# The first z product of the first batch group, computed in two column ranges

**Profiler page.** The page is one execution under the profiler, slowest core; times in us unless marked ns, Lnnn a source line. Parts: engine busy times, 40 slices in busy tenths (PEclk is TensorE's granted clock), DMA queues, the critical chain, the costliest instruction groups (busy, mean ns, idle before and its releaser), DMA issues.

```text
span 636.9 us, 12984 instructions
## 1 busy us (share of the span) xinstructions
PE 611.7 (96%) x3743; PEld 474.7 (75%) x3743; DVE 455.8 (72%) x1303; ACT 411.3 (65%) x987; POOL 128.3 (20%) x122
## 2 busy tenths in 40 slices
PE   8999999999999999999999898999999999999997
PEld 6688987899878998788997666666666666666664
DVE  6766453555545456363342699999999999999995
ACT  6344332523546225462132689999999999999995
POOL 6331253022520134301133500010000000000000
PEclk9999999999999999999999998999999999999999
DMA  3010200311444113340117899888888888888831
GB/s 120 18 51 16 67 18 1 116 33 34 166 149 149 32 33 117 140 160 12 34 59 240 172 356 344 182 192 184 189 184 185 185 185 184 184 187 184 187 94 41
DMA packets 48804, 82.58 MB, mean 130 GB/s; under 512 B 5120, under 2 KB 13952, under 8 KB 48640
## 3 DMA queue, kind: packets, MB, share of 16 engines
q1 hardware_dynamic: 48336, 82.07, 48.4%
q10 hardware_dynamic: 432, 0.07, 0.1%
HBM read 52.76 MB, written 29.36 MB: 129 GB/s over the span
## 4 chain that ended last, share of the span: by engine, by line
PE 59%; ACT 29%; issue 8%; DVE 2%; DMA 1%; ACTq 0%; DVEq 0%
ACT v L1625 19%; ACT p_t L1611 8%; PE ps_v L108 6%; PE ps_v L110 6%; PE ps_v L109 6%; PE ps_u L108 5%; PE ps_u L110 5%; PE ps_u L109 5%; PE ps_z L1300 5%; PE ps_z L1305 5%; PE ps_z L1301 4%; PE ps_p L567 3%; PE ps_k L89 1%; PE ps_t L89 1%; PE ps_s L1659 1%
## 5 line engine op out<-in xcount | busy, mean ns | idle before, releaser
L1625 ACT ACTIVATE v<-v,low 128x512 f32<-128x512 f32 x256 | 183.9, 732 | 0.2 <-DVE low L1645 0.2
L1645 DVE CUSTOM_DVE_ANT_0 v<-ps_s,pL 128x512 f32<-128x512 f32 x256 | 167.4, 682 | 4.8 <-issue 2.3
L89 PEld LDWEIGHTS ps_t<-ident,v_raw 128*128 128x128 f32 x1024 | 112.8, 141 | 44.0 <-ACT p_t L1611 10.5
L89 PE MATMUL ps_t<-ident,v_raw 128*128 128x128 f32 x1024 | 122.3, 243 | 13.1 <-ACT p_t L1611 10.9
L1659 PE MATMUL ps_s<-pL,pH 128*128 128x512 f32 x256 | 123.0, 481 | 2.6 <-DVE low L1645 1.3
L1673 DVE COPY p_t<-ps_t 128x512 f32<-128x512 f32 x128 | 87.9, 687 | 1.5 <-PE ps_t L89 1.5
L1611 ACT ACTIVATE p_t<-ps_t 128x512 f32<-128x512 f32 x128 | 76.3, 596 | 1.4 <-PE ps_t L89 1.2
L1659 PEld LDWEIGHTS ps_s<-pL,pH 128*128 128x128 f32 x256 | 48.2, 189 | 31.1 <-DVE low L1645 17.4
L1596 POOL TENSOR_TENSOR o_n<-o_n,x 128x512 f32<-128x512 f32 x15 | 19.4, 1291 | 251.9 <-DVE o_n L1684 251.9
L1133 DVE TENSOR_TENSOR ut<-ps_u,ut 128x512 fp32r<-128x512 f32 x44 | 30.4, 690 | 51.4 <-ACT ut L982 51.4
L108 PE MATMUL ps_v<-rH,ut 128*128 128x384 f32 x192 | 64.9, 338 | 0.0
(11 more groups left out here) (258 smaller groups left out, 1070.3 us busy)
## 6 DMA issues: line engine op xcount, KB each, us to landing
pH<-qk_dram SPq DMA_DIRECT2D x64, 256.0 KB, 6.8
pL<-qk_dram SPq DMA_DIRECT2D x64, 256.0 KB, 7.7
qk_dram<-qk SPq DMA_DIRECT2D x12, 512.0 KB, 3.3
x_ln<-in_x SPq DMA_DIRECT2D x16, 256.0 KB, 2.9
x_res<-in_x SPq DMA_DIRECT2D x16, 256.0 KB, 2.7
x_dram<-v SPq DMA_DIRECT2D x16, 256.0 KB, 3.1
v_sb<-v_dram SPq DMA_DIRECT2D x16, 256.0 KB, 9.4
x<-x_dram SPq DMA_DIRECT2D x16, 256.0 KB, 5.4
```

Of the source, the lines that this page charges most:

```text
L89: return pe.transpose(out.bitcast(F32R), raw, ident[:, :])
L1625: act.activation(s_ring[:, n % RING, :], s_ring[:, n % RING, :], ACT.Exp, bias=low[:, n:n + 1], scale=-1.0, accum_out=lsum[par][:, n:n + 1 ...
L1645: dve.tensor_tensor_reduce(s_ring[:, n % RING, :], ps_s[S_BANK[n]][:, :], mask[:, n // HEADS, :], -SCALE, 3.0e38, ALU.add, ALU.min, low[:, ...
```

**Timings so far.**

| | before |
|---|---|
| median of three runs | 638.56 us (638.47 to 639.58) |
| the profiled execution, its time | 638.66 us |
| the profiled execution, its span | 636.9 us |
| TensorE busy | 611.7 us (96%) |
| VectorE busy | 455.8 us (72%) |
| ScalarE busy | 411.3 us (65%) |
| GpSimd busy | 128.3 us (20%) |
| mean granted TensorE clock | 0.994 of full speed |
| TensorE idle before L1300, waiting for ScalarE's `v_h` of L1089 | 1.3 us, once |

**Reference program.**

```python
h = jnp.maximum(_layernorm(x), 0.0)              # x: (16, 512, 128)
def euler_step(h, _):                            # inside _L0_gnn_ref, 8 times
    ax = jnp.einsum('nm,bmd->bnd', adj_mx, h)
    f = alph * 0.5 * (ax - h) + h @ w_eff - h + x0
    return (h + dt * f, None)
...
x = x + _L0_gnn_ref(h, adj, ...)
h = jnp.maximum(_layernorm(x), 0.0)
# _L1_gnn_ref: q, k, v from h @ W, four heads of 32, mask where adj == 0
attn = jax.nn.softmax(scores, axis=-1)
out = jnp.einsum('bhij,bhjd->bhid', attn, v)
x = x + out                                      # heads put side by side
```

**Modification.** The z product of row tile 0 in group 0 leaves `cube` and goes to a new function. It runs twelve matmuls on the 384 columns of batches 0 to 2, waiting for three batches of `v2_h` and `v2_l`, and then twelve on the 128 columns of batch 3, waiting for the fourth. All other z products and all y products stay as they are.

```diff
+        def first_cube():
+
+            high, low = (keep[part][2] for part in ("pH", "pL"))
+            for lo, hi in ((0, GB - 1), (GB - 1, GB)):
+                out = ps_z[0][:, lo * D:hi * D]
+
+                def part(tile, m):
+                    return tile[:, m, lo:hi, :].rearrange("p b d -> p (b d)")
+
+                wait(pe, v2h_done, hi)
+                for m in range(T):
+                    pe.matmul(out, high[:, m, 0:128], part(v2_h, m), start=(m == 0), stop=False)
+                    pe.matmul(out, low[:, m, 0:128], part(v2_h, m), start=False, stop=False)
+                wait(pe, v2l_done, hi)
+                for m in range(T):
+                    mm = pe.matmul(out, high[:, m, 0:128], part(v2_l, m), start=False, stop=(m == T - 1))
+            return mm
+
         def z_step(g, t):
+            if isinstance(g, int) and (g, t) == (0, 0):
+                first_cube().then_inc(z_mm, 1)
+                return
             if t < 2:
```

**Effect.** Change in run time: -0.14%.

| | before | after |
|---|---|---|
| median time, 22 runs each | 638.99 us (638.44 to 640.1) | 638.31 us (637.43 to 639.09) |
| after / before | | 0.9986, 95% interval 0.998 to 0.9992 |
| the profiled execution, its time | 638.66 us | 639.08 us |
| the profiled execution, its span | 636.9 us | 637.2 us |
| last v product to second z product, starts | 4.55 us | 3.57 us |

A forecast was written before the change was run, and what follows sets the result against it. TensorE bounds the kernel where the change acts, with one hole: from 90.72, 2.04 us to 92.76 and 1.45 to 94.21 start the second z product 0.9 us earlier, giving 637.7 us, range 636.9 to 639.0.

The forecast's parts named there:

- The cost of the 384-column part: First z product of group 0: twelve 384-column matmuls at 0.17 us fill TensorE's hole, 2.04 us, ending at 92.76.
- The cost of the 128-column part: First z product, batch 3: twelve 128-column matmuls at an estimated 0.12 us each, 1.45 us, ending at 94.21.
- the forecast of 0.9 us at the second z product: Group 0 on TensorE: the second z product, at 95.10 us before, starts 0.9 us earlier after the change.
- The strongest counter-case: Batch 3's twelve narrow matmuls cost 0.24 us each, 2.9 us, to 95.66; kernel 639.1 us; no chance of its own given.
- the pace of the transposes: Batch 3's 128-column matmuls at 0.075 us: product waits for low part, ends about 93.86, gaining 1.24 us; no chance given.
- its 2.90 us for twelve: First z product before the change: twelve 512-column matmuls at 0.24 us, 2.90 of the 4.38 us between the hole's start and the second z product.
- That GpSimd's low part of batch 3 is no wait: First z product: GpSimd's low part ends at 93.51 us, before the eight high matmuls end at 93.7.
- That nearly all reaches the end, since TensorE stays the bound: Rest of the groups: TensorE stays the bound, so nearly all of the 0.9 us reaches the end, 637.7 us.

**Why the prediction was right.**

**The cause.** In the kernel before, TensorE stood idle once in the groups: from the end of group 0's last v product to the moment at which ScalarE had rounded batch 3's slab (1.31 us idle, 1.48 by the pace of the stream; below, the hole). After the change the first z product's 384 columns of batches 0 to 2 run there, and the second z product starts 3.57 us after the last v product's start where it was 4.55: 0.98 us earlier. That lead is still there when the attention begins (287.06 against 288.08 us), and the medians differ by 0.68 us, ratio 0.9986 (0.998 to 0.9992).

**That the hole is worth filling, and nothing else gives the gain: shown.** With the same split but both ranges waiting for batch 3, the second z product came 0.59 us later than before and the kernel took 639.51 us against 638.83 of the kernel before on the same chip. With 0.93 us of useless matmuls in the hole the time stayed (638.93 against 638.83); the same matmuls one product later cost 0.2%.

**The cost of the 384-column part, 2.04 us forecast: 2.12 measured.** The forecast took the pace of the v products, rounded to 0.17 us; it is 0.177.

**The cost of the 128-column part, 1.45 us forecast: 1.28 measured.** No matmul of that width and format was in the profile, so 0.12 us each was pieced together from the transposes' 0.075 and the difference of two weight loads' durations, 0.048. Measured was 0.107 to 0.111. The argument holds, that the pace of so narrow a matmul goes with its weight load: with half of the weight columns the load's duration fell from 0.19 to 0.14 us and the pace to 0.06, while 64 instead of 128 data columns left it at 0.111. The two parts were off in opposite directions, by 0.08 and 0.17 us, so the forecast of 0.9 us at the second z product came nearer to the measured 0.98 than its terms did. The strongest counter-case, 0.24 us for a narrow matmul, which would have made the kernel slower, did not occur; nor did the pace of the transposes. Some of the forecast's figures don't follow from its rows: the pace of 512 columns is 0.233 us, as its 2.90 us for twelve hold a slower first one; 12 x 0.12 is 1.44 and not 1.45; and at the transposes' pace the product would have ended at 93.81 (93.51 + 4 x 0.075) and not 93.86. The forecast doesn't hang on them.

The Trainium skill (TensorE: Matmul & The Clock Gate, section "LDWEIGHTS (loading the stationary operand)") has a weight load take its columns divided by 1.2 in ns. By that 128 columns give an estimate of 107 ns and 64 columns 53. The measured pace comes near to both, 107 to 111 and 60 ns; the duration that the traces give a load does not, 190 and 140 ns. The transposes here, with 128 weight columns too, go at 75 ns, under the page's figure; the measurements decide.

**That GpSimd's low part of batch 3 is no wait: held, narrowly.** It ended at 93.76 us and was wanted at 93.92. With two halves of 256 columns it did become a wait of 0.16 us, and that version gained no more at the second z product (3.59 us).

**That nearly all reaches the end, since TensorE stays the bound: held up to the attention.** The lead was 0.98 us at the second z product and 1.02 at the attention's first exponential. At the end there are only the times, 0.68 us in medians with an interval of 0.5 to 1.3, which is too wide to say whether a part is lost behind that point. What follows the last exponential takes 10.2 to 10.3 us with and without the change, so only the attention itself could take something back. In the first profile of the change 1.1 us seemed to be given back in the attention (249.1 against 248.0 us from first to last exponential). Two further profiles of each program show that this is the execution and not the change: 249.1, 248.2 and 248.0 us with it, 248.0, 248.3 and 248.7 without. The long ones, 249.1 and 248.7, are those in which TensorE's granted clock stood at 0.50 of full speed (1.2 of 2.4 GHz) in one piece of nearly 7 us near the attention's start: it fell while TensorE stood idle and stayed low while TensorE worked off a backlog. ScalarE, busy for 248.2 of the 249.1 us and so the bound of the attention, was idle there for 0.90 and 0.88 us, and for 0.30 to 0.35 in the other four. That is 0.55 us of the spread; the rest is not placed. The granted clock is read from the trace; that its placement costs this time is inferred from these profiles, since nothing here set it on purpose. A single execution can also lose 2 us ahead of all this: in one profile of the change, a run of 639.98 us, the last v product of group 0 came at 92.61 us in place of about 90.6. The time of one execution therefore says nothing on a change of this size.

**Predicted 637.7, measured 638.31 us.** The gain was forecast as 0.86 us and measured as 0.68 in medians (0.89 by the ratio, 0.51 to 1.28 by its interval). Most of the distance between the two times is that of before itself, 638.56 us in three runs and 638.99 in 22.

**What to carry to other kernels.**

Look for the one place where the bound engine waits for the last of several equal inputs, and give it the columns whose inputs are already there; the first part needs to be only as long as the hole. Cutting 512 columns into 384 + 128 cost 0.6 us by itself, because a narrow matmul's pace is that of its weight columns (0.107 to 0.111 us for 128 data columns, where 512 take 0.233); 256 + 256 is nearly free (0.117 us against 0.233 for 512 columns), and with other work put where it would wait for GpSimd that version entered the attention 1.5 us earlier than before and took 637.6 us against 638.83, and 637.45 against 639.17. For effects below the spread of single executions, compare distances between fixed points in the traces, and take the times from many runs.

**What the runs showed of the hardware.**

The pace of matmuls on the rounded parts (`fp32r` in the trace), with 128 weight columns, was 0.111 us at 64 data columns, 0.107 to 0.111 at 128, 0.117 at 256, 0.177 at 384 and 0.233 at 512: nearly flat up to 256, then by columns. With 64 weight columns and 128 data columns it was 0.06 us. The weight load, whose duration in the trace (190 ns) is longer than that pace, overlaps with its neighbours. The Trainium skill (TensorE: Matmul & The Clock Gate, section "Back-to-back issue gap") gives about 81 ns at 128 columns and 131 ns at 512 for a stream of loads and matmuls, and names no number format there; the runs differ, with 107 to 111 and 233 ns, and stand.

And the same program's attention lasted 248.0 to 249.1 us in profiles that agree within 0.05 us on the way to it, from group 0's last v product to the first exponential. The longest had TensorE's low clock in one piece of 6.8 us, the others in two of 3.4. That spread is as large as the whole gain studied here.
